# First round's expert rows scattered by rank and token, score products in groups of four

### Which function is being tuned?

```python
combined = g * mem_out + (1.0 - g) * attn
x = layernorm(x + combined @ Wo.T)
...
scores = softmax(x @ gate_weight.T)
topk_w, topk_idx = top_k(scores, 2)
topk_w = topk_w / (sum(topk_w) + 1e-20)
g = silu(x @ w_gate.T) * (x @ w_up.T)          # for each expert, width 176
y = sum over the two experts of cw * (g @ w_down.T)
y = y + swiglu_mlp(x, sw_gate, sw_up, sw_down) # shared, width 352
x = layernorm(x + y)
```

### Which lines change?

- First-round tiles are written by GpSimd with indirect transfers to `y_pairs`, where each token has a row for either rank; SyncE reads 128 tokens with both ranks in one plain transfer. The second round keeps plain stores and indirect reads.
- The weight of a row is applied by ScalarE as it takes a tile from PSUM; the same one-hot product that finds the rows finds the weights, in two half-precision parts. VectorE then only adds.
- TensorE multiplies zeros 14 times before its first product and 12 times after the gate stage.
- TensorE issues the products of two units (two for maxima, two for exponentials) together, then the other stages of both units.
- Weight loads move from ScalarE's queue to SyncE's and to earlier places; three copies of the first stack move from SyncE to ScalarE; the gate stage comes earlier. The places of many stages in the timetables move by some units (not shown).

```diff
-OUT_RING = 4
+OUT_RING = 8
...
-    "split1_k.0", "k1", "v0", "low_k.0", "v1", "cos_q1", "sin_q0",
-    "sum_q.1", "exp_q", "sin_k0", "relu_q", "cos_k1", "sum_k.1", "split1_k.1", "split1_q.1", "gate",
+    "split1_k.0", "k1", "v0", "low_k.0", "v1", "gate", "cos_q1", "sin_q0",
+    "sum_q.1", "exp_q", "sin_k0", "relu_q", "cos_k1", "sum_k.1", "split1_k.1", "split1_q.1",
...
+LOADS_AT = {5: (0,), 6: (1,), 7: (2,), 8: (3,), 14: (4, 5), 15: (6,)}
...
+WARM_AT_START, WARM_FOR_STACK = 14, 12
...
-CHUNKS_AT = (-3, -2, -2, -2, -1, 0, 0, 1, 3, 9, 10, 12)
-DOWN_AT = {0: (3, 4, 5, 6), 1: (8, 10, 12, 13), 2: (15, 16, 18, 19), 3: (21, 24, 32, 33)}
...
+CHUNKS_AT = (-3, -2, -2, -1, -1, 0, 0, 1, 4, 10, 14, 15)
+DOWN_AT = {0: (2, 3, 4, 5), 1: (7, 10, 11, 15), 2: (17, 18, 19, 20), 3: (24, 32, 36, 43)}
...
-FETCH_AT = range(33, 33 + NT - TILES)
-COMBINE_LAG = 2
...
+LOAD_AT = range(33, 33 + NT - TILES)
+COMBINE_LAG = 3
...
+        def stack_part(eng, pair, w, j, g):
+
+            r, c = 2 * (pair % PAIRS), pair % HC
+            for n in (Q_ROWS, K_ROWS)[w][j]:
+                eng.dma_start(qk[64 * g + n * D:64 * g + (n + 1) * D, w, r:r + 2, :, :],
+                              part[w][j][64 * g:64 * g + 64, c, :]).then_inc(stacked[pair % PAIRS], 16)
...
+                if name == "load":
+                    n = j
+                    if n == 0:
+                        for ring in range(YRING):
+                            sp.wait_ge(y_scattered[ring], 16 * tiles_in(ring, 0, FIRST_TILE[1]))
+                        sp.wait_ge(pv_done, NG * TILES)
+                    if n >= OUT_RING:
+                        sp.wait_ge(combined, n - OUT_RING + 1)
+                    sp.dma_start(fetched[n % OUT_RING], y_pairs.rearrange("(k n p) h -> n p k h", k=2, p=P)[n]).then_inc(pair_loaded[n % OUT_RING], 16)
+                if name == "t_y" and round_of(j) > 0:
                     sp.wait_ge(yt_taken, j + 1)
-                    sp.dma_start(y_rows[j * P:(j + 1) * P, :], y_sb[j % YRING]).then_inc(y_stored[j % YRING], 16)
+                    sp.dma_start(y_rows[(j - FIRST_TILE[1]) * P:(j - FIRST_TILE[1] + 1) * P, :], y_sb[j % YRING]).then_inc(y_stored[j % YRING], 16)
...
+            def keep_warm(count):
+
+                zeros = probs_w[:, 0:320].bitcast(F16)
+                for _ in range(count):
+                    nc.tensor.matmul(ps_o[:, :], zeros[:, 0:P], zeros[:, P:P + S], start=True, stop=True)
...
-                        ins = nc.tensor.matmul(g[:, 0:M], lo_hot[24 * b + k], hi_hot[:, M * k:M * (k + 1)], start=(k == 0), stop=(k == K - 1))
+                        ins = nc.tensor.matmul(g[:, 0:3 * M], lo_hot[24 * b + k], hi_hot[:, 3 * M * k:3 * M * (k + 1)],
+                                               start=(k == 0), stop=(k == K - 1))
...
+            pe.wait_ge(zeros_ready, 1)
+            keep_warm(WARM_AT_START)
...
+                if name == "gate":
+                    keep_warm(WARM_FOR_STACK)
...
-            for i, u in slots():
+            def scores(i, u):
...
+            for i, u in slots():
+                if u % 2 == 0:
+                    scores(i, u)
+                    scores(i, u + 1)
+                n = UNITS * i + u - LAG
...
-                    act.wait_ge(y_stored[j % YRING], 16 * (j // YRING))
-                nc.scalar.activation(y_sb[j % YRING], ps_y, ACT.Copy, scale=1.0 / WSCALE).then_inc(yt_taken, 1)
+                    first = FIRST_TILE[round_of(j - YRING)]
+                    act.wait_ge((y_stored if first else y_scattered)[j % YRING], 16 * tiles_in(j % YRING, first, j))
+                if j in FIRST_TILE:
+                    after_turn(act, ("idx", round_of(j)))
+                nc.scalar.activation(y_sb[j % YRING], ps_y, ACT.Identity, scale=share_sb[:, j:j + 1], bias=zero_sb[:, 0:1]).then_inc(yt_taken, 1)
...
+                if s in (("split1_k.0", 0), ("low_k.0", 0)):
+                    j = int(name == "low_k.0")
+                    act.wait_ge((split1, low)[j][1], 1)
+                    act.wait_ge(ones_ready, 2)
+                    stack_part(nc.scalar, 0, 1, j, 0)
...
+            def scatter(j):
+
+                pool.wait_ge(yt_taken, j + 1)
+                nc.gpsimd.indirect_dma_start(y_pairs, bass.IndirectOffsetOnAxis(ap=pair_sb[:, j:j + 1], axis=0), y_sb[j % YRING], None,
+                                             bounds_check=2 * B * S - 1, oob_is_err=False)\
+                    .then_inc(y_scattered[j % YRING], 16)
...
-                if n in (0, NT - TILES):
+                if n == NT - TILES:
                     for ring in range(YRING):
-                        pool.wait_ge(y_stored[ring], 16 * stored_tiles(ring, upto))
-                if n >= OUT_RING:
+                        pool.wait_ge(y_stored[ring], 16 * tiles_in(ring, FIRST_TILE[1], upto))
+                if k == 0:
                     pool.wait_ge(combined, n - OUT_RING + 1)
-                nc.gpsimd.indirect_dma_start(fetched[n % OUT_RING][k], None, y_rows[0:upto * P, :],
+                nc.gpsimd.indirect_dma_start(fetched[n % OUT_RING][:, k, :], None, y_rows[0:(upto - FIRST_TILE[1]) * P, :],
                                              bass.IndirectOffsetOnAxis(ap=slot_sb[:, k, n:n + 1], axis=0))\
-                    .then_inc(rows_fetched[n % OUT_RING][k], 16)
+                    .then_inc(rows_fetched[n % TILES][k], 16)
...
-                if name == "fetch":
-                    for k in range(2):
-                        fetch(b, k, FIRST_TILE[1])
+                if name == "t_y" and round_of(b) == 0:
+                    scatter(b)
...
-                    ins = nc.vector.tensor_copy(idx_sb[:, FIRST_TILE[b]:FIRST_TILE[b] + TILE_BOUND[b]], g[:, 0:TILE_BOUND[b]])
+                    M, at = TILE_BOUND[b], slice(FIRST_TILE[b], FIRST_TILE[b] + TILE_BOUND[b])
+                    if b == 0:
+                        link(nc.vector.tensor_scalar(w_tmp[:, 0:M], g[:, 0:M], 0.0, float(2 * B * S), ALU.is_equal, ALU.mult))
+                        link(nc.vector.scalar_tensor_tensor(out=pair_sb[:], in0=g[:, 0:M], scalar=float(B * S - 1), in1=w_tmp[:, 0:M],
+                                                            op0=ALU.add, op1=ALU.add))
+                    link(nc.vector.tensor_scalar(w_tmp[:, 0:M], g[:, 0:M], 0.0, float(B * S), ALU.is_lt, ALU.mult))
+                    link(nc.vector.scalar_tensor_tensor(out=w_tmp[:, 0:M], in0=g[:, 0:M], scalar=-1.0, in1=w_tmp[:, 0:M],
+                                                        op0=ALU.add, op1=ALU.add))
+                    link(nc.vector.tensor_scalar(idx_sb[:, at], w_tmp[:, 0:M], 0.0, None, ALU.max))
+                    link(nc.vector.tensor_scalar(w_tmp[:, 0:M], g[:, M:2 * M], 1.0 / WSCALE ** 2, None, ALU.mult))
+                    ins = nc.vector.scalar_tensor_tensor(out=share_sb[:, at], in0=g[:, 2 * M:3 * M], scalar=1.0 / WSCALE ** 2,
+                                                         in1=w_tmp[:, 0:M], op0=ALU.mult, op1=ALU.add)
...
-                hot = hi_hot[:, 0:2 * M * K].rearrange("p (n j) -> p n j", j=K)
-                link(nc.vector.tensor_tensor(hot, small(r, 1).unsqueeze(2).broadcast_to([P, 2 * M, K]),
-                                             tile_no[:, 0:K].unsqueeze(1).broadcast_to([P, 2 * M, K]), ALU.is_equal))
+                hot = hi_hot[:, 0:2 * M * 3 * K].rearrange("p (k n c j) -> p k n c j", k=2, c=3, j=K)
+                link(nc.vector.tensor_scalar(w_parts[:, 0, :, 0:M], cw[:, :, N], WSCALE, None, ALU.mult))
+                link(nc.vector.scalar_tensor_tensor(out=w_parts[:, 1, :, 0:M], in0=cw[:, :, N], scalar=WSCALE, in1=w_parts[:, 0, :, 0:M],
+                                                    op0=ALU.mult, op1=ALU.subtract))
                 for k in range(2):
-                    half = hot[:, k * M:(k + 1) * M, :]
-                    link(nc.vector.tensor_tensor(half, half, token[:, N].unsqueeze(2).broadcast_to([P, M, K]), ALU.mult))
+                    first = NT * int(k == 1 or r > 0)
+                    link(nc.vector.tensor_tensor(hot[:, k, :, 0, :], small(r, 1)[:, k * M:(k + 1) * M].unsqueeze(2).broadcast_to([P, M, K]),
+                                                 tile_no[:, 0:K].unsqueeze(1).broadcast_to([P, M, K]), ALU.is_equal))
+                    for j in range(2):
+                        link(nc.vector.tensor_tensor(hot[:, k, :, 1 + j, :], hot[:, k, :, 0, :],
+                                                     w_parts[:, j, k, 0:M].unsqueeze(2).broadcast_to([P, M, K]), ALU.mult))
+                    link(nc.vector.tensor_tensor(hot[:, k, :, 0, :], hot[:, k, :, 0, :],
+                                                 token[:, first + N.start:first + N.stop].unsqueeze(2).broadcast_to([P, M, K]), ALU.mult))
...
-            def add_rows(n, k):
+            def add_fetched(n, k):
 
                 row = x_sb[:, n, :]
-                dve.wait_ge(rows_fetched[n % OUT_RING][k], 16 * (n // OUT_RING + 1))
```

(119 more changed lines are left out.)

24 lines of the change are left out of this document (8 added, 16 removed).

### Where does the old version spend its time?

The page is one execution under the profiler, slowest core; times in us unless marked ns, Lnnn a source line. Parts: engine busy times, 40 slices in busy tenths (PEclk is TensorE's granted clock), DMA queues, the critical chain, the costliest instruction groups (busy, mean ns, idle before and its releaser), DMA issues.

```text
span 505.5 us, 8915 instructions
## 1 busy us (share of the span) xinstructions
PE 437.2 (86%) x2690; PEld 216.0 (43%) x2690; DVE 369.3 (73%) x862; ACT 294.7 (58%) x613; POOL 203.6 (40%) x247
## 2 busy tenths in 40 slices
PE   5589999999988999999978698999999999996720
PEld 2324313432423442434424232357776787674510
DVE  0798878787897768888899867577645876456875
ACT  1423568578758658766696567665347444544451
POOL 7007620267164456161100520252542333457762
PEclk9869869999989989989999869999999999999975
DMA  6154010100100300104332230021142333445555
GB/s 198 63 192 156 1 63 2 48 17 3 53 13 2 104 2 1 53 13 134 115 90 84 59 81 19 12 67 50 46 121 64 89 89 104 119 114 157 147 151 184
DMA packets 30385, 38.95 MB, mean 77 GB/s; under 512 B 5644, under 2 KB 25708, under 8 KB 30252
## 3 DMA queue, kind: packets, MB, share of 16 engines
q1 hardware_dynamic: 25264, 22.75, 13.9%
q0 software_dynamic: 3744, 10.23, 8.1%
q10 hardware_dynamic: 1331, 5.41, 3.7%
HBM read 21.72 MB, written 10.22 MB: 63 GB/s over the span
## 4 chain that ended last, share of the span: by engine, by line
PE 63%; DVE 15%; issue 6%; ACT 6%; POOL 5%; DMA 4%; POOLq 0%; ACTq 0%; SPq 0%; DVEq 0%
PE bank L772 11%; PE bank L883 8%; PE bank L737 6%; PE bank L817 6%; PE bank L900 5%; DVE mx L1640 4%; PE bank L615 4%; ACT probs_w L1127 4%; PE bank L842 3%; DMA v_sb<-y_rows,slot_sb 3%; PE bank L610 2%; PE bank L788 2%; PE bank L672 2%; PE bank L679 2%; PE bank L725 1%
## 5 line engine op out<-in xcount | busy, mean ns | idle before, releaser
L1640 DVE TENSOR_REDUCE mx<-bank 128x1 f32<-128x512 f32 x256 | 164.1, 680 | 27.9 <-PE bank L883 27.5
L1127 ACT ACTIVATE probs_w<-bank 128x512 f32<-128x512 f32 x256 | 143.8, 598 | 62.0 <-PE bank L900 61.3
L883 PE MATMUL bank<-stack 48*128 48x512 f16 x256 | 91.2, 412 | 13.3 <-DVE mx L1640 7.4
L900 PE MATMUL bank<-stack 50*128 50x512 f16 x256 | 92.6, 409 | 10.4 <-ACT probs_w L1127 9.1
L772 PE MATMUL bank<-probs_w,v_sb 128*32 128x512 f32 x512 | 75.4, 663 | 0.7 <-ACT probs_w L1127 0.7
L883 PEld LDWEIGHTS bank<-stack 48*128 48x128 f16 x256 | 19.9, 95 | 90.5 <-DVE mx L1640 50.6
L817 PE MATMUL bank<-work,stack 128*128 x276 | 49.0, 313 | 5.4 <-issue 4.0
L1002 ACT ACTIVATE stack<-bank 128x176 f32<-128x176 f32 x46 | 14.6, 317 | 52.8 <-PE bank L817 52.7
L1194 POOL TENSOR_TENSOR work<-work,cs_sb 128x1024 f32<-128x1024 f32 x12 | 28.0, 2354 | 34.3 <-ACT work L943 34.3
L900 PEld LDWEIGHTS bank<-stack 50*128 50x128 f16 x256 | 20.7, 94 | 44.1 <-ACT probs_w L1127 40.3
L842 PE MATMUL bank<-probs_w,stack 88*128 x276 | 37.9, 273 | 0.9 <-DVE stack L1534 0.9
(11 more groups left out here) (191 smaller groups left out, 759.3 us busy)
## 6 DMA issues: line engine op xcount, KB each, us to landing
stack<-work SPq DMA_DIRECT2D x96, 64.0 KB, 2.6
y_rows<-stack SPq DMA_DIRECT2D x46, 128.0 KB, 2.6
stack<-wguT ACTq DMA_DIRECT2D x5, 704.0 KB, 4.3
xT_sb<-xT SPq DMA_DIRECT2D x4, 512.0 KB, 6.5
x_sb<-x SPq DMA_DIRECT2D x1, 2048.0 KB, 8.4
x_rows<-x_sb SPq DMA_DIRECT2D x4, 512.0 KB, 3.1
out<-x_sb SPq DMA_DIRECT2D x16, 128.0 KB, 3.1
linear<-wdT ACTq DMA_DIRECT2D x1, 1408.0 KB
```

Of the source, the lines that this page charges most:

```text
L883: nc.tensor.matmul(banks[max_bank(n)][:, :], qk[r0:r0 + KS, 0, i % RING, h // ROW_GROUPS, t * P:(t + 1) * P], qk[r0:r0 + KS, 1, i % RING, ...
L900: nc.tensor.matmul(banks[bank][:, :], qk[r0:r1, 1, j % RING, h // ROW_GROUPS, t * P:(t + 1) * P], qk[r0:r1, 0, j % RING, h // ROW_GROUPS, ...
L1127: nc.scalar.activation(probs[:, n % 8, :], banks[score_bank(n)][:, :], ACT.Exp, scale=SCALE)\
L1640: nc.vector.tensor_reduce(mx[:, i % 2, max_column(h, t):max_column(h, t) + 1], banks[max_bank(n)][:, :], AX_X, ALU.max)\
```

### How long did it take before?

| | before |
|---|---|
| median of 3 runs | 513.06 us (507.41, 513.31, 513.06) |
| the profiled execution | 507.3 us |
| its span in the profile | 505.5 us |
| TensorE busy | 437.2 us (86%) |
| VectorE busy | 369.3 us (73%) |
| ScalarE busy | 294.7 us (58%) |
| GpSimd busy | 203.6 us (40%) |

### What was predicted before the run?

TensorE was taken to pace the attention loop and the expert tiles until first-round reads crowd GpSimd, second-round indirect reads the last 19 us. 3.5 + 5 + 7 - 2 = 13.5 us off 513 gave 499 us, range 487 to 509.

### Did it help?

| | before | after |
|---|---|---|
| median, measured together (4 runs each) | 510.24 us (506.34 to 513.31) | 493.31 us (490.18 to 494.96) |
| the profiled execution | 507.3 us | 494.26 us |
| its span | 505.5 us | 492.4 us |

What follows compares the result with a forecast made beforehand.

Steps and rivals of the forecast that it cites:

- its sum of 13.5 us: Whole kernel: start 3.5, loop 5 and tiles 7 us gained, 2 us given back, against a median of 513 us.
- the loop: Attention loop: new groups of four score products save 0.18 us each, 11 us if TensorE alone bound; counted as 5 us.
- the largest term of the prediction: Expert tiles: with plain reads of first-round results GpSimd has only the gathers left there, about 7 us gained.
- The prediction's slower case: Groups make TensorE wait for two exponentials, scatters hold up the output ring: 26 us lost, 10 won, 528 us; chance 0.06.
- The start: Kernel start: products on zeros give most of 2.65 us, earlier gate stage and ScalarE's stack copies about 1; counted as 3.5 us.
- The zeros: Start: fourteen products on zeros fit into TensorE's 6.2 us wait for xT and give back most of 2.65 us.
- the gate stage and the copies: Start: the earlier gate stage and three stack copies issued by ScalarE give about 1 us more.
- The term of minus 2 us: First-round tiles: scatter with gather takes GpSimd 2.5 us, just above TensorE's 2.3, and one-hot work triples; 2 us lost.

### Why was the prediction right in its sum, and where it missed?

The prediction gave 499 us within 487 to 509, faster by over 2% with a chance of 0.67. The time was 493.31 us, 3.3% below the kernel before. That its sum of 13.5 us comes so near the 13.1 us of the profiled executions is partly luck: the loop gave 3.5 us less than counted, and the first 31 tiles, with the stretch ahead of them, gave back 1.5 us where a loss of 2 us was counted.

The main cause of the gain that the runs show is the largest term of the prediction: the indirect reads of the first round's rows left GpSimd. It put them at 7 us. Between the down products of tile 30 and tile 45 the kernel before took 42.1 us and the changed one 35.7, 6.4 us less, with TensorE's work the same (32.6 and 32.3 us). With these reads alone put back on GpSimd, and plain stores in place of the scatters, that stretch took 39.8 us, and the ratio to the kernel before rose from 0.9665 to 0.9763, about 5 us, though with overlapping intervals. The stretch sorts all eight profiled kernels: with GpSimd's indirect reads 39.8, 40.7, 41.2 and 42.1 us, with plain reads by SyncE 35.7, 35.9, 36.1 and 36.6. So the mechanism held, and the size was 4 to 6.4 us. GpSimd issues an indirect transfer every 1.25 us; with two reads and a gather a tile costs it 3.75 us, above TensorE's 2.3. Its 30 transfers filled some 37.6 of the 42.1 us in this way, though only 28.6 us count as busy, as 0.30 us lie between any two. VectorE waited for the late rows (6.2 us), and TensorE behind it for the hidden rows. The rest of the 6.4 us was not tried by itself; the kernel with the reads put back still had the ring of eight buffers and the later adds.

The step that failed is the loop. "I count 5 us" for groups of four score products was worth nothing that can be measured: with the groups alone undone the ratio to the kernel before was 0.9657 against 0.9665, and the loop took 242.8 us against 243.0. The prediction priced TensorE's side, 0.18 us for each new group, and took half of it off for the engines behind. The groups did save TensorE 2.2 us of busy time from the first to the last group's output (216.9 us with them, 219.1 without). But its waits for VectorE's maxima were 12.6 us with the groups and 4.8 without: the maxima of two units are asked for at once, and VectorE reduces them one after the other at 0.68 us each. The prediction's slower case had looked at ScalarE's exponentials as the thing that might hold TensorE; those waits were shorter with the groups, 7.6 us against 10.5. (The sum of that case, 513 - 10 + 26, is 529 us, not 528.) The loop is still 1.5 us shorter than before, and all the changed kernels profiled, with and without groups, took 151.7 to 152.5 us from its second to its eleventh group against 154.0 before; so the cause may lie in what they share, such as the timetables, which were not tried alone.

The start was predicted at 3.5 us, and the first group's output came 3.6 us earlier, but not by the parts that were counted. The zeros were to fit into the 6.2 us in which TensorE waits for xT and to return 2.65 us. They kept TensorE 0.8 us past that, to 7.0 us; the first eight products did fall to 3.60 us, but without the zeros the first score product came only 0.7 us later, and the first group's output 1.0 us earlier. With the gate stage and the copies put back, counted at 1 us, VectorE's first maximum came 0.7 us later and the first group's output 0.9 us earlier. What goes with the length of the start is TensorE's granted clock from 60 to 70 us: 0.50 in the kernel before and 0.53 with reads, groups, zeros and gate undone, whose first outputs came at 76.6 and 74.9 us; 0.75 in the changed kernel (72.9 us); 0.95 to 0.99 in the other five (70.4 to 72.0 us). What set that clock was not tried, and each is one execution. The Trainium skill ("TensorE: Matmul & The Clock Gate", the section on the clock gate) says that half clock is the default of an idle TensorE and that activity releases it; by their durations the first eight products agree, 3.6 to 3.7 us behind zeros and 5.1 to 6.3 us without, though the granted clock reads 1.00 from 0 to 12 us with zeros and without.

The term of minus 2 us for scatters and the wider one-hot work was too large. The first 31 tiles became 2.5 us shorter (93.6 to 91.1), and with plain stores in place of the scatters they took 92.0 us; what shortened them is not shown. GpSimd did run at 2.57 us a tile and fell 4 us behind, but with four output buffers TensorE kept its step. The stretch from the attention loop to the first tile's down product, in which the wider one-hot product of the first round lies, became 1.0 us longer (28.5 to 29.5).

Undone singly, the reads, the groups, the zeros and the gate stage with its copies raised the ratio to the kernel before by 1.0, -0.1, 0.3 and 0.8 percentage points, 1.9 in all; undone together by 2.8 (0.9944 against 0.9665). Each single interval overlaps that of the changed kernel, so of the four only the reads, by their own stretch, are shown to matter. What is left without the four, timetables and the rest, accounts for about 0.6%. Why the whole exceeds its parts was not settled.

### What carries over to other kernels?

Where an engine issues indirect transfers, count its issue time per step of the loop against the step itself: at 1.25 us each, a third one in a step of 2.3 us set the pace although TensorE had the higher busy share. Writing rows by their final place lets the reading side be plain; here the writing side cost no time (91.1 us for the first 31 tiles with scatters, 92.0 with plain stores). When products are issued together, look first at the engine that takes their results: the groups saved TensorE 2.2 us of work, its waits for VectorE's maxima grew by 7.8 us, and the loop was no shorter for them.

### What did the runs show of the hardware?

Two small VectorE operations on the gate's columns took 2.32 us while GpSimd worked on a pair of 1.13 us operations, and 0.42 us when it was idle, in two kernels that differ in the place of these operations and of three copies. The Trainium skill ("SBUF — State Buffer", the section on its two separate sides) says that VectorE and GpSimd share one pair of ports that is held for a whole instruction; the trace agrees, each VectorE operation having lasted about as long as one of GpSimd's.

An indirect write of 128 rows occupied GpSimd as an indirect read did: 0.99 us and 0.95 us, with 0.30 us between either and the next. Zeros that ended 3.8 us ahead of the first score products did not keep the clock: its grant was 0.99 from 19 to 24 us, when TensorE was mostly idle, and 0.50 (1.2 GHz) from 24 to 30 us.
